# Phase 1 of a two-layer graph kernel: rows 0 and 1 alternate block by block, and the sum of the scales moves

**Trace summary.** One profiled execution on the slowest core, in us unless ns is written; L12 is line 12 of the kernel. 1 busy time (PEld: TensorE's weight loads), 2 busy tenths in 40 slices (PEclk: granted clock), 3 DMA queues, 4 the chain that ended last, 5 costly groups with the idle time before them and its releaser, 6 DMA issues.

```text
span 2173.3 us, 26168 instructions
## 1 busy us (share of the span) xinstructions
PE 2131.8 (98%) x9472; PEld 1757.3 (81%) x9472; DVE 1766.8 (81%) x1833; ACT 1574.5 (72%) x2199; POOL 59.5 (3%) x23
## 2 busy tenths in 40 slices
PE   7999999999999999999999999989999999999997
PEld 6788888888888888888888787868888888888885
DVE  7989696777675756667669999999899999998996
ACT  7878595766564645656568888878788788787884
POOL 0000000000000000000000101020000000000000
PEclk9999999999999999999999999999999999999998
DMA  9999797887776766888879999989999999999994
GB/s 370 397 341 366 245 360 254 272 297 237 262 263 202 249 208 194 267 271 281 310 233 373 353 386 367 362 296 376 384 394 385 384 398 378 396 386 384 398 378 194
DMA packets 206401, 698.27 MB, mean 321 GB/s; under 512 B 21568, under 2 KB 38336, under 8 KB 206272
## 3 DMA queue, kind: packets, MB, share of 16 engines
q1 hardware_dynamic: 205696, 696.34, 89.1%
q10 hardware_dynamic: 576, 0.26, 0.0%
HBM read 692.32 MB, written 4.19 MB: 320 GB/s over the span
## 4 chain that ended last, share of the span: by engine, by line
PE 83%; DVE 8%; issue 4%; DMA 3%; POOL 2%; ACT 1%; SPq 0%; ACTq 0%; POOLq 0%
PE acc L553 82%; DVE raw_r L461 5%; DMA raw<-AT 3%; POOL rstd L262 2%; PE acc L523 1%; DVE stats L391 1%; PE acc L532 0%; DVE rows L366 0%; DVE w_lo L348 0%; DVE y_r L419 0%; DVE turn L360 0%; DMA bias_sb<-bias 0%; ACT rows L301 0%; ACT hi L322 0%; ACT hi L319 0%
## 5 line engine op out<-in xcount | busy, mean ns | idle before, releaser
L461 DVE TENSOR_TENSOR raw_r<-raw,hi 128x1024 fp32r<-128x1024 f32 x1312 | 1547.2, 1219 | 123.3 <-ACT hi L322 52.3
L322 ACT ACTIVATE hi<-raw 128x1024 fp32r<-128x1024 f32 x800 | 834.4, 1058 | 229.5 <-PE acc L553 223.2
L553 PE MATMUL acc<-hi,w_hi 128*128 128x512 f32 x2048 | 598.0, 391 | 11.5 <-DVE w_lo L348 10.5
L553 PE MATMUL acc<-raw_r,w_hi 128*128 128x512 f32 x2048 | 597.8, 391 | 3.7 <-DVE raw_r L461 3.2
L553 PE MATMUL acc<-hi,w_lo 128*128 128x512 f32 x2048 | 595.6, 390 | 0.0
L319 ACT ACTIVATE hi<-raw 128x1024 fp32r<-128x1024 f32 x512 | 536.0, 1050 | 27.0 <-DMA raw<-AT 15.4
L553 PEld LDWEIGHTS acc<-hi,w_hi 128*128 128x128 f32 x2048 | 383.5, 188 | 92.9 <-issue 11.3
L553 PEld LDWEIGHTS acc<-raw_r,w_hi 128*128 128x128 f32 x2048 | 383.1, 188 | 91.2 <-DVE raw_r L461 12.4
L553 PEld LDWEIGHTS acc<-hi,w_lo 128*128 128x128 f32 x2048 | 385.3, 188 | 80.7
L553 PE MATMUL acc<-hi,feats_r 128*128 128x512 f32 x1024 | 316.1, 390 | 0.0
L553 PE MATMUL acc<-raw_r,feats_r 128*128 128x512 f32 x1024 | 315.4, 389 | 0.5 <-DVE raw_r L461 0.5
(11 more groups left out here) (43 smaller groups left out, 216.1 us busy)
## 6 DMA issues: line engine op xcount, KB each, us to landing
raw<-AT SPq DMA_DIRECT2D x800, 512.0 KB, 5.0
raw<-A SPq DMA_DIRECT2D x512, 512.0 KB, 5.4
feats<-x SPq DMA_DIRECT2D x16, 256.0 KB, 12.0
out<-rows SPq DMA_DIRECT2D x8, 512.0 KB, 6.5
rows<-d ACTq DMA_DIRECT2D x1, 96.0 KB, 3.5
rows<-filt ACTq DMA_DIRECT2D x1, 96.0 KB, 5.2
w_sb<-weight ACTq DMA_DIRECT2D x1, 64.0 KB, 2.6
bias_sb<-bias ACTq DMA_DIRECT2D x1, 0.5 KB, 6.1
```

Of the source, the lines that this page charges most:

```text
L322: act.activation(slot(hi, n, HI_RING), slot(raw, n, RAW_RING), ACT.Copy).then_inc(hi_ready, 1)
L461: dve.tensor_tensor(slot(lo, n, RAW_RING), slot(raw, n, RAW_RING), slot(hi, n, HI_RING).bitcast(F32), ALU.subtract).then_inc(lo_ready, 1)
L553: done = pe.matmul(acc[into][:, h, :], w, tile[:, h * BANK:(h + 1) * BANK], start=start, stop=False, skip_group_check=True)
```

**Old kernel.**

| what | measured |
|---|---|
| median of three runs | 2174.22 us |
| the profiled execution, its own time | 2175.08 us |
| its span in the trace | 2173.3 us |
| TensorE busy with matmuls | 2131.8 us (98%), 9472 of them |
| VectorE, ScalarE busy | 1766.8 us (81%), 1574.5 us (72%) |
| mean transfer rate over the span | 321 GB/s |
| w_lo split of a half chunk of x (VectorE) | 687 ns, 128 times |
| w_hi split of a half chunk of x (ScalarE) | 624 ns, 128 times |

**Computes.**

```python
def layer0(x, d_list, adj, weight, filt, bias):
    xw = x @ weight
    Vxw = adj @ xw
    scale = jnp.sum(d_list * filt * d_list, axis=0)
    return adj @ (scale[:, None] * Vxw) + bias

def layer1(X, H):
    msg = jnp.matmul(H.T, X)
    inv_deg = 1.0 / H.sum(axis=0)
    inv_deg = jnp.where(jnp.isinf(inv_deg), 0.0, inv_deg)
    return msg * inv_deg[:, None]

x = layernorm(x + layer0(x, d_list, adj, weight, filt, bias))
x = layernorm(x + layer1(x, adj))
```

**Patch.** The blocks of rows 0 and 1 of phase 1 alternate over the chunks of x: (0,0), (0,1), (1,1), (0,2), (1,2) up to (0,7), (1,7). The first two blocks of row 2 follow, then the dual block of row 1, and then the rest of row 2. Three rows are thus in progress around there, so row 2 gets other accumulators, and the waits for accumulators of rows 2 to 4 follow them. The sum of the scales moves from the start of VectorE's program to behind its first unit of the third block.

```diff
--- before.py
+++ after.py
@@ -37,11 +37,17 @@
 
 def schedule(NC):
 
-    blocks = [(1, 0, J, False) for J in range(NC)]
-    for I in range(1, NC - 1):
+    blocks = [(1, 0, 0, False)]
+    for J in range(1, NC):
+        blocks += [(1, 0, J, False), (1, 1, J, False)]
+    blocks += [(1, 2, 2, False), (1, 2, 3, False), (1, 1, 0, True)]
+    for I in range(2, NC - 1):
         singles, duals = list(range(I, NC)), list(range(I))
-        lead = 3 if I == 1 else 1
-        blocks += [(1, I, J, False) for J in singles[:lead]]
+        lead = 3 if I == 2 else 1
+        if I > 2:
+            blocks += [(1, I, J, False) for J in singles[:lead]]
+        else:
+            blocks.append((1, 2, 4, False))
         singles = singles[lead:]
         while singles or duals:
             blocks += [(1, I, J, True) for J in duals[:1]] + [(1, I, J, False) for J in singles[:1]]
@@ -155,10 +161,12 @@
             return acc[q][:, :, :].rearrange("p h (t f) -> p (h t) f", f=P)
 
         def main_of(phase, I):
-            return 2 * (I % 2) if phase == 1 else I % 4
+            if phase == 1:
+                return 1 if I == 2 else 2 * (I % 2)
+            return I % 4
 
         def side_of(I):
-            return 2 * (I % 2) + 1
+            return 0 if I == 2 else 2 * (I % 2) + 1
 
         def chunk_of(tensor, c):
             return tensor[:, c * CHUNK:(c + 1) * CHUNK]
@@ -348,6 +356,18 @@
                 dve.tensor_tensor(w_lo[:, m % W_RING, :], half_of(y if op else feats, J, half),
                                   w_hi[:, m % W_RING, :].bitcast(F32), ALU.subtract).then_inc(w_lo_ready, 1)
 
+            def sum_scale():
+                dve.wait_ge(small_loaded, 48)
+                dve.tensor_tensor(filt_sb, d_sb, filt_sb, ALU.mult).then_inc(scale_step, 1)
+                dve.wait_ge(scale_step, 1)
+                dve.tensor_tensor(filt_sb, filt_sb, d_sb, ALU.mult).then_inc(scale_step, 1)
+                dve.wait_ge(scale_step, 2)
+                dve.tensor_tensor(scale[:, :], filt_sb[:, 0, :], filt_sb[:, 1, :], ALU.add).then_inc(scale_step, 1)
+                for r in range(2, NR):
+                    dve.wait_ge(scale_step, r + 1)
+                    dve.tensor_tensor(scale[:, :], scale[:, :], filt_sb[:, r, :], ALU.add).then_inc(scale_step, 1)
+                dve.wait_ge(scale_step, NR + 1)
+
             def scale_y(I):
                 dve.wait_ge(turned, turn_no(1, I) + 1)
                 dve.tensor_tensor(by_row(y, I), by_tile(main_of(1, I)), per_row(scale, I),
@@ -441,17 +461,6 @@
                 dve.copy_predicated(deg, no_inv, zero).then_inc(deg_step, 1)
                 dve.wait_ge(deg_step, 6)
 
-            dve.wait_ge(small_loaded, 48)
-            dve.tensor_tensor(filt_sb, d_sb, filt_sb, ALU.mult).then_inc(scale_step, 1)
-            dve.wait_ge(scale_step, 1)
-            dve.tensor_tensor(filt_sb, filt_sb, d_sb, ALU.mult).then_inc(scale_step, 1)
-            dve.wait_ge(scale_step, 2)
-            dve.tensor_tensor(scale[:, :], filt_sb[:, 0, :], filt_sb[:, 1, :], ALU.add).then_inc(scale_step, 1)
-            for r in range(2, NR):
-                dve.wait_ge(scale_step, r + 1)
-                dve.tensor_tensor(scale[:, :], scale[:, :], filt_sb[:, r, :], ALU.add).then_inc(scale_step, 1)
-            dve.wait_ge(scale_step, NR + 1)
-
             for b, (phase, I, J, dual) in enumerate(blocks):
                 for u in range(UNITS):
                     n = UNITS * b + u
@@ -500,6 +509,8 @@
                     r = due(2, n, TAKE + 15)
                     if r is not None:
                         lower_x1(r)
+                    if n == 2 * UNITS:
+                        sum_scale()
                     if n == DEG:
                         invert_degrees()
             e = 2 * NC - 1
@@ -535,7 +546,9 @@
             def take_acc(phase, I):
 
                 if phase == 1:
-                    if I >= 2:
+                    if I == 4:
+                        pe.wait_ge(side_kept, 2)
+                    elif I >= 3:
                         pe.wait_ge(y_ready, I - 1)
                     return
                 e = norm_no(phase, I)
@@ -573,8 +586,11 @@
                             transpose(kind, r)
                     if u == 0 and b == begins[phase, I]:
                         take_acc(phase, I)
-                    if u == 0 and dual and b == first_dual[I] and I >= 3:
-                        pe.wait_ge(side_kept, I - 2)
+                    if u == 0 and dual and b == first_dual[I] and I >= 2:
+                        if I in (2, 4):
+                            pe.wait_ge(y_ready, I - 1)
+                        else:
+                            pe.wait_ge(side_kept, I - 2)
                     if phase == 3:
                         if u == 0 and I == 0:
                             pe.wait_ge(x1_ready, J + 1)
```

**Outcome.** About level: a run takes 0.17% less time than it did.

| | before | after |
|---|---|---|
| median, 22 runs of each | 2174.18 us (2173.36 to 2176.03) | 2170.65 us (2169.95 to 2171.63) |
| the profiled execution, its own time | 2175.08 us | 2170.19 us |
| its span in the trace | 2173.3 us | 2168.4 us |

The ratio is 0.9983, with a 95% interval of 0.9977 to 0.9989: 3.5 us less.

What follows compares the result with a forecast made beforehand. Transfers were taken to bound the first 110 us. Six chunks of x at 0.5 us gave 3 us, plus a few tenths for shared splits and nothing for the earlier start: 2171.0 us, 0.15% less, range 2166 to 2175 us.

Steps and rivals of the forecast that it cites:

- What bounds the stretch: In the first 110 us the transfers bound the kernel; TensorE starves 1.3 us for each chunk of x.
- six chunks of x about 0.5 us each, 3 us: Six chunks of x spread over two blocks: deficit falls from 1.3 to about 0.8 us each, 3 us gained.
- 223 ns a matmul: Where TensorE is fed, 179 matmuls took 40 us: 223 ns each, 1.34 us a unit.
- the shared splits: Rows 0 and 1 share splits of x, relieving ScalarE; TensorE's 1.5 us idle around row 0's turn may shorten, a few tenths.
- TensorE's early start: Without VectorE's 8.3 us bias wait, TensorE starts up to 3 us earlier but catches up with transfers sooner; counted as nothing.
- The other side: The strongest way to a slower result: a wider stall at row 0's turn loses the 3 us gain; slower had chance 0.12.
- The stall feared at the turn: Row 0's turn falls where transfers still lead and waits for two more units to land, about 2.6 us.
- ScalarE's pace: After the turn, two unshared blocks run at ScalarE's pace, 1.06 + 0.185 us a unit before splits, above 1.34 us.
- The 2177 us: The time forecast if the 3 us gain were lost to a wider stall at the turn of row 0.

**Why the prediction was right.**

- **What bounds the stretch.** The prediction said that transfers bound the single blocks of rows 0 and 1 as long as x comes with them. Shown: with the loads of chunks 1 to 7 of x moved out of these blocks into later ones (and the early splits reading chunk 0 in their place, as many as before), the old order took 2166.69 us instead of 2174.10, and TensorE had 45 to 46 matmuls in every 10 us between 20 and 100 us, instead of 38 to 42 between 40 and 90 us.
- **The size.** It gave six chunks of x about 0.5 us each, 3 us, because a chunk that comes with two blocks meets twice the slack. Measured: 3.5 us for the whole change, 3.7 us for the order alone (2170.43 against 2174.10). The same sum can be read off the traces at one point. When row 0 is turned (its accumulator multiplied by the weight), 48 more units have passed than before; their matmuls are worth 65.3 us, their 25.2 MB take 61.5 us at 409 GB/s, and the turn starts 60.8 us later, close to the second: 4.5 us ahead, in two executions that lie 4.9 us apart, 1.4 us more than the medians. While the transfers are behind, the 48 units cost transfer time, and that is 3.8 us shorter than the TensorE time that they cost when they stood behind the turn. That is the main cause of the gain. The total of x's bytes is unchanged, and so is its cost to the transfers. One reading was off: the prediction took 223 ns a matmul (1.34 us a unit) from a count in 40 us, but 480 in a row took 108.81 us, 226.7 ns each (1.36 us a unit). By these its own sum gives 3.8 us and not 3. That its 2171.0 us came within 0.4 us of the median is in part luck: the few tenths that it counted for the shared splits, which weren't there, made up for some of this.
- **The sum of the scales.** The prediction counted nothing for TensorE's early start, because it would only catch up with the transfers sooner. Shown: with the sum moved alone the kernel took 2173.97 us against 2174.10, though its first matmul came at 6.9 us instead of 10.5. It is the transfers that take the early start back: with chunks 1 to 7 of x moved to later blocks the same move was worth 3.1 us (2166.69 to 2163.58).
- **The shared splits.** It counted a few tenths for ScalarE's relief at the turn of row 0. The wait at the turn did shrink, from 1.5 to 1.0 us, but not by the splits: with all 14 that the new order saves put back the wait was 0.9 us and the time 2170.68 us. That step of the reasoning failed, at little cost to the sum. What else shortened the wait wasn't tried.
- **The other side.** The stall feared at the turn, 2.6 us of waiting for two more units, didn't come: the wait was 1.0 us. Nor is ScalarE's pace a limit. The prediction put its unit above TensorE's 1.34 us by adding the means of the activation and of the accumulator read (1.06 + 0.185 us) before splits; in the trace of the old order with x moved to later blocks the two overlap and units start as close as 1.04 us apart, and TensorE was fully fed beside it. The 2177 us rested on these two steps.

**What to carry to other kernels.**

Where the transfers set the pace of a stretch and TensorE waits in it, move units there that take TensorE longer than the transfers: each then costs its transfer time instead of its TensorE time (here 1.28 against 1.36 us, 48 times). Judge a step by whether it changes the bytes or the compute ahead of the point where the transfers catch up. Starting an engine earlier was worth 0.1 us here, within the noise, while x came in those blocks, and 3.1 us, for a first matmul 3.9 us earlier, once x came later. Interleaving spreads a side load but does not take it away: here it gained 3.5 us, and with chunks 1 to 7 of x out of those blocks altogether the changed kernel came to 2162.54 us, which shows 8.1 us still lying with when x is loaded (in a kernel whose early splits read chunk 0 of x in place of their own, so it is a bound and not a version). Before you add the means of instructions on one engine, look in its timeline whether they overlap.

**What the runs showed of the hardware that was not expected.**

A chunk of x costs the transfers more than a unit of adj with the same 0.52 MB. From 20 to 90 us the kernel before moved:

```profile
DMA packets 12974, 27.36 MB, mean 391 GB/s; under 512 B 927, under 2 KB 7071, under 8 KB 12969
```

and the kernel with the old order, chunks 1 to 7 of x moved to later blocks and the sum of the scales behind the second block, which loads only units there:

```profile
DMA packets 7845, 28.62 MB, mean 409 GB/s; under 512 B 871, under 2 KB 871, under 8 KB 7839
```

The packets under 2 KB and not under 512 B are those of x, 7071 - 927 = 6144 of them, none in the other kernel; at 512 B, the length of a row of x, they are 3.15 MB. The other 24.2 MB would take 59.2 us at the 409 GB/s of the second line, so x took about 10.8 of the 70 us, 1.8 us a chunk (an estimate from these rows) against 1.28 us for a unit. The Trainium skill, page "DMA: Bandwidth & Descriptors", section "Why small descriptors are slow (HBM only)", gives each packet a fixed overhead of about 3 cycles beside one for every 32 bytes; by that, 512-byte packets would be some 16% slower (an estimate from that page, with 4 KB packets barely touched). The trace agrees in direction; the 1.8 against 1.28 us is 40%, so that rule alone doesn't account for it here.
